# Attention sums of a graph network: self loop, own row and input added by identity products in PSUM

### Which function is being tuned?

```python
h = jnp.maximum(_layernorm(x, axis=-1), 0.0)          # then h @ W.T, (n, H, HD)
src, dst = edges and one self loop for every node
alpha = leaky_relu(a_src[src] + a_dst[dst], 0.2)
e = jnp.exp(alpha - segment_max(alpha, dst)[dst])
e = e / segment_sum(e, dst)[dst]
out = segment_sum(h[src] * (e[:, :, None] + 1.0), dst)
x = x + out
h = jnp.maximum(_layernorm(x, axis=-1), 0.0)          # into the relational layers
```

### What does the change do?

The self loop, the own row and x are no longer added by VectorE. The own row is stored next to the source row in one buffer (`both`), both are weighted in one pass over twice the rows, and the own row's weighted columns, weight and plain columns are put into PSUM by a product with an identity whose element of slot 0 is zero (`ident0`); x is added to the plain columns in the same way. The segment product accumulates on top. Columns stand as weighted row, weights, plain row. Row g\*384 + 3p + j of a table now belongs to slot p of tile j in group g, where it was g\*384 + 128j + p, so a partition's three rows lie side by side; this holds for the tables of every stage. The loads run three and four groups ahead, and the order of work within a step is set anew. The stage that streams the nodes is not touched but for the tables' rows.

```diff
+WEIGHTED, PLAIN = 0, D + HEADS
+TINY = 1.0e-30
+ROUND = 3
...
-        l0 = [sb(f"l0{u}", [P, G, 3 * D]) for u in range(SLOTS_G)]
-        msg0 = [sb(f"msg0{u}", [P, G, SEG]) for u in range(2)]
-        den, rden, pself = (sb(n_, [P, G, HEADS]) for n_ in ("den", "rden", "pself"))
+        both = [sb(f"both{v}", [P, G, 2, SEG]) for v in range(ROUND)]
+        weights = sb("weights", [P, NT * 2 * HEADS])
+        rden = sb("rden", [P, G, HEADS])
 
...
-        zsum, t_nbr, t_own, t_att, *t_sum = free[2 * SLOTS_G:]
+        zsum, own_x = free[2 * SLOTS_G], hdst[0:ROUND]
...
-            return t.rearrange("(j p) f -> p j f", p=P)
+            return t.rearrange("(p j) f -> p j f", j=G)
...
+        def pair_rows(table, g):
+
+            return table[bass.ds(g * (G * P), G * P), :].rearrange("(p j) (k f) -> p j k f", j=G, k=2)
+
...
-            def b_load(g, u):
-                sp.dma_start(l0[u][:, :, 0:2 * D], slot_rows(l0_tab, g)).then_inc(b_ld[u], 16)
-                sp.dma_start(l0[u][:, :, 2 * D:3 * D], slot_rows(xd_tab, g)).then_inc(b_ld[u], 16)
-                sp.dma_start(same[u][:, :, :], slot_rows(same_tab, g)).then_inc(b_ld[u], 16)
-
...
+            def row_load(place):
+                g, u, _ = place
+                if is_group(g):
+                    wait(sp, b_seg, G * (g - ROUND + 1))
+                    sp.dma_start(both[u % ROUND][:, :, :, PLAIN:], pair_rows(l0_tab, g)).then_inc(b_row[u % ROUND], 16)
+                    sp.dma_start(own_x[u % ROUND][:, :, :], slot_rows(xd_tab, g)).then_inc(b_row[u % ROUND], 16)
+
+            def same_load(place):
+                g, u, _ = place
+                if is_group(g):
+                    wait(sp, b_seg, G * (g - SLOTS_G + 1))
+                    sp.dma_start(same[u][:, :, :], slot_rows(same_tab, g)).then_inc(b_ld[u], 16)
+
...
+            def b_step(g, u, i):
+                row_load(at_group(g, u, i, ROUND))
+                same_load(at_group(g, u, i, ROUND + 1))
+                x1_store(at_group(g, u, i, 0))
+                h_store(at_group(g, u, i, -2))
+            steps(sp, b_step, ROUND + 1, 4)
...
-            nc.gpsimd.iota(slot_row[:, :], [[P, NT]], base=N, channel_multiplier=1).then_inc(s_iota, 1)
+            nc.gpsimd.iota(slot_row[:, :].rearrange("p (g j) -> p g j", j=G), [[G * P, GROUPS], [1, G]], base=N, channel_multiplier=G).then_inc(s_iota, 1)
...
-            def plain(g, u, i):
-                act.wait_ge(b_ld[u], 48 * (i + 1))
-                wait(act, b_seg, G * (g - 1))
-                nc.scalar.copy(msg0[u % 2][:, :, D:2 * D], l0[u][:, :, 0:D]).then_inc(b_plain, 1)
...
+            def carry(place, j):
+                g, u, _ = place
+                if is_group(g):
+                    if j == 0:
+                        act.wait_ge(b_msg, g + 1)
+                    if j == 0 and isinstance(g, int) and g == 0:
+                        held = no_carry[:, :]
+                    else:
+                        act.wait_ge(b_seg, G * g + j)
+                        held = psum[(G * u + j - 1) % UG][0:1, 0:SEG]
+                    nc.scalar.copy(both[u % ROUND][0:1, j, 0, :], held).then_inc(b_carry, 1)
+
...
+            order.mark(nc.vector.tensor_copy(ident0[:, :], ident[:, :]))
+            order.wait()
+            nc.vector.memset(ident0[0:1, 0:1], 0.0)
...
-            def weigh(g, u, i):
-                w = logit[:, bass.ds(g * (G * HEADS), G * HEADS)].rearrange("p (g h) -> p g h", h=HEADS)
-                dve.wait_ge(b_ld[u], 48 * (i + 1))
-                wait(dve, b_seg, G * (g - 1))
-                nc.vector.tensor_tensor(heads(msg0[u % 2][:, :, 0:D]), heads(l0[u][:, :, 0:D]), per_head(w), ALU.mult)
-                nc.vector.tensor_copy(msg0[u % 2][:, :, 2 * D:SEG], w).then_inc(b_msg, 1)
-                nc.vector.tensor_tensor(t_sum[u % 2][:, :, :], l0[u][:, :, D:2 * D], l0[u][:, :, 2 * D:3 * D], ALU.add).then_inc(b_plus, 1)
-
...
+            def weigh(place):
+                g, u, i = place
+                if is_group(g):
+                    v = u % ROUND
+                    w = weights[:, bass.ds(g * (G * 2 * HEADS), G * 2 * HEADS)].rearrange("p (t h) -> p t h", h=HEADS)
+                    rows = both[v][:, :, :, :].rearrange("p j k f -> p (j k) f")
+                    dve.wait_ge(b_row[v], 32 * (SLOTS_G // ROUND * i + u // ROUND + 1))
+                    wait(dve, b_seg, G * (g - ROUND + 1))
+                    nc.vector.tensor_tensor(heads(rows[:, :, 0:D]), heads(rows[:, :, PLAIN:]),
+                                            w.unsqueeze(3).broadcast_to([P, 2 * G, HEADS, HD]), ALU.mult)
+                    nc.vector.tensor_scalar(rows[:, :, D:PLAIN], w, TINY, None, ALU.max).then_inc(b_msg, 1)
...
+            def summed(u):
+                w = u % 2
+                return banks[:, G * w:G * (w + 1), :]
+
+            def shares(place):
+                g, u, _ = place
+                if is_group(g):
                     if not (isinstance(g, int) and g + 1 >= GROUPS):
-                        weigh(g + 1, (u + 1) % SLOTS_G, i + (u + 1) // SLOTS_G)
                         dve.wait_ge(b_carry, G * (g + 1) + 1)
                     dve.wait_ge(b_seg, G * (g + 1))
-                    sums = banks[:, G * w:G * (w + 1), :]
-
-                    ins = nc.vector.tensor_tensor(den[:, :, :], sums[:, :, 2 * D:SEG], w_own, ALU.add)
-                    ins.then_inc(b_den, 1)
-                    dve.wait_ge(b_plus, g + 1)
-                    nc.vector.tensor_tensor(t_nbr[:, :, :], t_sum[w][:, :, :], sums[:, :, D:2 * D], ALU.add).then_inc(b_nbr, 1)
-                    dve.wait_ge(b_den, g + 1)
-                    nc.vector.reciprocal(rden[:, :, :], den[:, :, :]).then_inc(b_rden, 1)
-                    if not (isinstance(g, int) and g == 0):
-                        scale_first(g - 1, 1 - w)
+                    nc.vector.reciprocal(rden[:, :, :], summed(u)[:, :, D:PLAIN]).then_inc(b_rden, 1)
+
+            def attended(place):
+                g, u, i = place
+                if is_group(g):
                     dve.wait_ge(b_rden, g + 1)
-                    nc.vector.tensor_tensor(pself[:, :, :], w_own, rden[:, :, :], ALU.mult).then_inc(b_pself, 1)
-                    nc.vector.tensor_tensor(heads(t_att[:, :, :]), heads(sums[:, :, 0:D]), per_head(rden[:, :, :]), ALU.mult)\
+                    wait(dve, b_st[u], 32 * i)
+                    wait(dve, b_h, g - SLOTS_G + 1)
+                    nc.vector.tensor_tensor(heads(x1e[u][:, :, :]), heads(summed(u)[:, :, 0:D]), per_head(rden[:, :, :]), ALU.mult)\
                         .then_inc(b_att, 1)
-                    dve.wait_ge(b_pself, g + 1)
-                    nc.vector.tensor_tensor(heads(t_own[:, :, :]), heads(l0[u][:, :, D:2 * D]), per_head(pself[:, :, :]), ALU.mult)\
-                        .then_inc(b_own, 1)
+
+            def add_plain(place):
+                g, u, _ = place
+                if is_group(g):
                     dve.wait_ge(b_att, g + 1)
-                    nc.vector.tensor_tensor(t_nbr[:, :, :], t_nbr[:, :, :], t_att[:, :, :], ALU.add).then_inc(b_nbr, 1)
-                    if not (isinstance(g, int) and g == 0):
-                        scale_second(g - 1, 1 - w)
-                    dve.wait_ge(b_nbr, 2 * g + 2)
-                    wait(dve, b_st[u], 32 * i)
-                    nc.vector.tensor_tensor(x1e[u][:, :, :], t_own[:, :, :], t_nbr[:, :, :], ALU.add).then_inc(b_x1, 1)
+                    nc.vector.tensor_tensor(x1e[u][:, :, :], x1e[u][:, :, :], summed(u)[:, :, PLAIN:SEG], ALU.add).then_inc(b_x1, 1)
+
...
-            def b_body(i):
-                for u in range(SLOTS_G):
-                    g = SLOTS_G * i + u
-                    pe.wait_ge(b_ld[u], 48 * (i + 1))
-                    wait(pe, b_x1, g - 1)
-                    for j in range(G):
-                        pe.wait_ge(b_carry, G * g + j + 1)
-                        nc.tensor.matmul(psum[G * (u % 2) + j][:, 0:SEG], same[u][:, j, :], msg0[u % 2][:, j, :],
-                                         start=True, stop=True).then_inc(b_seg, 1)
-            turns(pe, b_body, L_TURNS)
+            def own_terms(place, j):
+                g, u, i = place
+                if is_group(g):
+                    v, at = u % ROUND, psum[G * (u % 2) + j]
+                    if j == 0:
+                        pe.wait_ge(b_msg, g + 1)
+                        pe.wait_ge(b_row[v], 32 * (SLOTS_G // ROUND * i + u // ROUND + 1))
+                        wait(pe, b_x1, g - 1)
+                    nc.tensor.matmul(at[:, 0:SEG], ident0[:, :], both[v][:, j, 1, :], start=True, stop=False)
+                    nc.tensor.matmul(at[:, PLAIN:SEG], ident0[:, :], own_x[v][:, j, :], start=False, stop=False)
+
+            def segments(place, j):
+                g, u, i = place
+                if is_group(g):
+                    if j == 0:
+                        pe.wait_ge(b_ld[u], 16 * (i + 1))
+                    pe.wait_ge(b_carry, G * g + j + 1)
```

(143 more changed lines are left out.)

### What did one profiled run look like?

How to read it: one execution, slowest core, us unless ns; L and a number is a source line. 1 busy time by engine, 2 the same in 40 slices (tenths; PEclk the granted TensorE clock), 3 DMA queues, 4 the chain that set the end, 5 groups by cost and what they waited for, 6 DMA issues and landing times.

```text
span 2599.0 us, 50415 instructions
## 1 busy us (share of the span) xinstructions
PE 2029.4 (78%) x10205; PEld 1364.1 (52%) x10205; DVE 1944.0 (75%) x6447; ACT 1463.1 (56%) x4070; POOL 1572.8 (61%) x1591
## 2 busy tenths in 40 slices
PE   5878788888888881566666799998999887767774
PEld 3666566666666661222222566665666554444443
DVE  7766777788788767899999688876888765555554
ACT  4766777788788770455554455555555443333332
POOL 3555556656666667777100666637666377777776
PEclk9988999999999995555555899999999998888887
DMA  5999999888888883577765666646666453344442
GB/s 160 219 209 209 230 233 219 244 239 239 244 252 246 246 220 104 135 206 207 211 201 160 166 171 173 172 128 173 172 171 174 134 152 111 114 121 119 122 120 59
DMA packets 610348, 466.58 MB, mean 180 GB/s; under 512 B 60613, under 2 KB 528766, under 8 KB 610272
## 3 DMA queue, kind: packets, MB, share of 16 engines
q1 hardware_dynamic: 559520, 391.44, 53.7%
q0 software_dynamic: 50752, 74.36, 12.7%
HBM read 249.74 MB, written 219.85 MB: 181 GB/s over the span
## 4 chain that ended last, share of the span: by engine, by line
PE 32%; POOL 22%; issue 15%; DVE 13%; DMA 12%; ACT 5%; SPq 1%; DVEq 0%; POOLq 0%; ACTq 0%
PE banks L1294 14%; POOL xg L492 8%; POOL hT_all L492 6%; POOL out L498 6%; DMA xg<-in_x,dstg_i 5%; PE banks L1269 4%; DMA xn<-in_x 4%; PE banks L1306 4%; PE banks L1307 4%; ACT ah L566 3%; PE banks L1284 2%; PE banks L1285 2%; DMA hT_all<-h_tab,src_row 2%; DVE stats L808 2%; POOL place_tab L498 2%
## 5 line engine op out<-in xcount | busy, mean ns | idle before, releaser
L492 POOL DMA_INDIRECT hT_all<-h_tab,src_row x594 | 580.8, 978 | 504.6 <-SPq L293 256.2
L1083 DVE SCALAR_TENSOR_TENSOR msg<-banks,coef,msg 128x128 f32<-128x128 f32 x1782 | 599.9, 348 | 340.5 <-ACT msg L732 240.4
L1294 PE MATMUL banks<-basis_sb,pairT 128*128 128x512 f32 x1188 | 645.0, 627 | 0.0
L1306 PEld LDWEIGHTS banks<-wl,pairT 128*128 128x128 f32 x1188 | 231.2, 198 | 315.8 <-issue 181.5
L732 ACT ACTIVATE msg<-banks,coef 128x128 f32<-128x128 f32 x594 | 218.3, 368 | 308.4 <-PE banks L1294 307.9
L1269 PE MATMUL banks<-msg,same 128*128 128x260 f32 x396 | 243.8, 719 | 132.5 <-ACT msg L685 132.5
L492 POOL DMA_INDIRECT xg<-in_x,src_i x198 | 192.1, 970 | 252.7 <-ACT ah L566 188.6
L1183 PE MATMUL banks<-hT_all,wl 128*128 128x512 f32 x392 | 218.8, 641 | 104.1 <-DVE hT_all L874 102.7
L723 ACT COPY pairT<-banks 128x255 f32<-128x255 f32 x594 | 217.0, 365 | 134.5 <-PE banks L1285 132.7
L492 POOL DMA_INDIRECT src_row<-place_tab,src_i x198 | 203.9, 1030 | 70.5 <-issue 64.4
L1269 PEld LDWEIGHTS banks<-msg,same 128*128 128x128 f32 x396 | 98.9, 310 | 277.1 <-ACT msg L685 254.7
(11 more groups left out here) (160 smaller groups left out, 4127.7 us busy)
## 6 DMA issues: line engine op xcount, KB each, us to landing
same<-same_tab SPq DMA_DIRECT2D x264, 192.0 KB, 3.8
l_tab<-e SPq DMA_DIRECT2D x132, 192.0 KB
l<-l_tab SPq DMA_DIRECT2D x66, 384.0 KB, 3.4
xn<-in_x SPq DMA_DIRECT2D x98, 256.0 KB
h_tab<-h0n SPq DMA_DIRECT2D x98, 256.0 KB
h_tab<-h2n SPq DMA_DIRECT2D x98, 256.0 KB
h_tab<-h1n SPq DMA_DIRECT2D x98, 256.0 KB
out<-on SPq DMA_DIRECT2D x98, 256.0 KB
```

The source lines that it names most:

```text
L492: nc.gpsimd.indirect_dma_start(out=rows, out_offset=None, in_=table, in_offset=bass.IndirectOffsetOnAxis(ap=index, axis=0)).then_inc(ready ...
L1083: nc.vector.scalar_tensor_tensor(out=msg[j % UG][:, :], in0=psum[2 + j % 3][:, b * D:(b + 1) * D], scalar=coef[:, l, bass.ds(LG * i + j, 1 ...
L1294: nc.tensor.matmul(psum[2 + j % 3][:, :], pairT[j % UG][:, P:2 * P], basis_sb[:, l, :], start=True, stop=True)\
L1306: nc.tensor.matmul(at, pairT[j % UG][:, 0:P], wl[:, l, :], start=True, stop=False)
```

### How long did it take before?

| quantity | value |
|---|---|
| median of three runs | 2594.08 us |
| lowest to highest | 2583.76 to 2595.09 us |
| profiled execution, its own time | 2600.84 us |
| span of the profiled execution | 2599.0 us |
| busy share of the span: PE, DVE, ACT, POOL | 78%, 75%, 56%, 61% |
| DMA queue of hardware descriptors, share of 16 engines | 53.7% |
| TensorE granted clock, mean | 0.868 |

### What happened to the run time?

Faster: a run takes 3.0% less time than it did.

| | before | after |
|---|---|---|
| median | 2594.59 us | 2514.99 us |
| lowest to highest | 2583.76 to 2601.03 us | 2513.1 to 2523.33 us |
| span of the profiled execution | 2599.0 us | 2521.5 us |
| first to last segment product | 369.8 us | 294.7 us |
| the same, a group of three tiles | 5.60 us | 4.47 us |

The ratio of after to before is 0.9702, 95% interval 0.9681 to 0.9722: 3.0% faster. The kernel before was measured once more for the comparison, hence the slightly other median. The spans differ by 77.5 us, and the attention sums alone by 75.1 us; the rest is spread thinly. From the last segment product to the relational layers' first product by the loop weights 25.3 us became 22.9 us, those layers took 1127.0 and then 1124.5 us from first to last such product, and the stage before the sums 1 us more.

A forecast was written before the change was run, and what follows sets the result against it. VectorE was taken to bound the attention sums; 5.6 to 4.4 us a group over 66 groups gives 79 us, longer packets 10 us, so 2594 - 89 = 2505 us, range 2450 to 2570, provided TensorE's clock rises.

The forecast's parts named there:

- VectorE bounds the stage before: Attention-sum stage, 370 us or 5.6 us a group: VectorE sets the pace, busy 93 of 100 us, TensorE 65 us.
- VectorE's work falls to about 3.8 us a group: Attention sums: VectorE loses four wide passes of about 0.55 us each and two small ones, leaving about 3.8 us a group.
- The doubled weighting pass: Attention sums, VectorE: weighting twice the rows in one pass was estimated to add 0.45 us.
- TensorE needs at most 3.8 us a group at full clock: Attention sums: 648 product columns a tile need at most 1.28 us, 3.8 us a group, priced from the relational layers.
- The clock rises: Attention sums: the added products fill TensorE's gaps and lift its granted clock from 0.50; a condition of the forecast.
- 4.4 us a group: Attention sums: TensorE and VectorE come to about the same length, 4.4 us a group, 79 us less over 66 groups.
- one uncovered gap of the carry: Attention sums: new products cover all but one gap where a product waits for ScalarE's carry copy, some 0.6 us.
- Longer packets take 10 us from all stages: Transfers of all stages: grouped slot rows make packets three times as long in many transfers, put at 10 us.
- The way to the other side: Attention sums: clock stays at 0.50, products take 7.6 us a group, kernel ends at 2716 us; slower had chance 0.10.

### Why was the prediction right?

The forecast was 2505 us, 2450 to 2570; measured were 2515 us. The main cause of the outcome: the change takes passes off VectorE, which bounded the attention sums (its work there fell from 344 to 233 us), and the products that it gives TensorE instead lift TensorE's clock from 0.50 to 1.00, so that the chain in which each product waits for ScalarE's copy of the last one's sum does not take over. The stage fell from 369.8 to 294.7 us. Its length over 66 groups of three tiles, by what was changed ("VectorE relieved" stands for all of the change but the identity products):

| first to last segment product | TensorE's clock 0.50 | clock 1.00 |
|---|---|---|
| all VectorE passes of before | 369.8 us (before) | 368.1 us (before, with useless products on TensorE) |
| VectorE relieved | 334.8 us (after, without identity products) | 290.4 us (after, with useless products); 294.7 us (after) |

- **VectorE bounds the stage before: right.** It was busy 93 of 100 us, and with TensorE's clock raised to 1.00 by useless products the kernel took the same time, ratio 0.9995 (0.998 to 1.001).
- **VectorE's work falls to about 3.8 us a group: right, on the safe side.** Its busy time in the stage fell from 344 to 233 us, 5.2 to 3.5 us a group. The sum comes to 3.8 us because it starts from the stage's 5.6 us a group and not from VectorE's own 5.2 us. The doubled weighting pass was put at 0.45 us more and cost 0.40 us (558 to 958 ns).
- **TensorE needs at most 3.8 us a group at full clock: right.** It was busy 251 us in the stage, 3.8 us a group, and 239 us, 3.6 us a group, with the loads issued six groups ahead. The price per column, taken from a relational layer in which TensorE had no gaps, carried over.
- **The clock rises: right, and worth more than the forecast said.** It was named as the condition of the forecast, because of the added products; that the old products alone would have become the limit at the low clock was not said, and the rise is half of the gain. Without the identity products the clock stayed at 0.50, one product followed the other through ScalarE's copy every 1.69 us, 5.07 us a group, and the kernel was only 1.3% faster (ratio 0.9872). With useless products put there instead, TensorE had more to do and the stage lost another 44 us. The argument for the rise was weak, though: it compared the busy share of the stage, 65%, with 74% at a clock of 0.86 in the last layer. The run without identity products was 73% busy at 0.50, and the kernel before with useless products 68% busy at 1.00, so the busy share did not tell the level. The Trainium skill, "TensorE: Matmul & The Clock Gate", section "Why this matters for your kernels", advises to keep TensorE continuously busy for throughput; the runs agree, since products put into the gaps took the clock from 0.50 to 1.00.
- **4.4 us a group: measured 4.47 us, for partly another reason, so that the closeness is partly luck.** The forecast put the time above 3.8 us down to one uncovered gap of the carry, ScalarE's copy between two products, and had no term for the loads. The change issues the loads of a group's rows three groups ahead, where the kernel before issued them six ahead and VectorE never waited for one in this stage. The trace of after showed VectorE waiting 44.5 us in all for x's rows, whose load was the largest piece of the chain of waits (26.7% from 1100 to 1300 us). With the loads six groups ahead in place of three the stage took 269.2 us, 4.08 us a group, and there TensorE's products (89%) and the carry copy (9%) made up the chain. So the gap of the carry, some 0.4 us by the copy's share of that chain, costs less than the 0.6 us allowed for it, and the shorter lead of the loads costs some 0.4 us a group: with six groups ahead the stage's gain is 101 us in place of 75.
- **Longer packets take 10 us from all stages: wrong.** This term is most of the difference between 2505 and 2515 us: the stage gave 75 of the 79 us forecast for it, and by the spans of the profiled executions the rest of the kernel gave 2 us in place of 10. The new order of rows alone, in the kernel before, gave a ratio of 0.9987 (0.9972 to 1.0002), where 10 us would be 0.996, with 374 in place of 610 thousand packets; the old order put back into the kernel after left its stage at 295.3 us against 294.7 us. The DMA engines were busier for it, 0.94 against 0.81 at 267 and 261 GB/s, but the time was not: what shortened the waits for rows was to issue their loads earlier. The Trainium skill, "DMA: Bandwidth & Descriptors", section "Specifications", gives 512 B as the least transfer for line rate; that no time was gained beyond rows of 512 B agrees, while the busy share, higher at 512 B for about the same rate, does not show it.
- **The way to the other side, 2716 us with the clock at 0.50 under the added products, did not occur.** No run held the low clock under these products through the stage, so its price was not tried.

### What carries over to other kernels?

Before relieving the engine that bounds a stage, price the next limit in the state in which it will run: here the chain of products and carries stood at 5.07 us a group behind VectorE's 5.60 us, because TensorE ran at its low clock, and relief alone could give 35 us. Work moved onto an engine that idles between dependent steps can pay twice, by what it takes away elsewhere and by the clock that it brings; a run with useless products prices the second part by itself. When a change rearranges buffers, compare how far ahead each load is issued before and after, counted up to the instruction that first reads it: here the change cut six groups to three, which left about one group's time before the weighting and cost 25 us. Look at that before counting packets.

### What did the runs show of the hardware that was not expected?

TensorE stayed at 0.50 through a stage in which its records filled 73 of 100 us (120 records, two a product, each product waiting for a copy of 365 ns), and held 1.00 in one where they filled 68 of 100 us (315 records). Records are longer at the low clock, 706 against 385 ns for the same 260 columns, so busy shares at the two levels are not to be compared.

The load of 192 KB of x's rows took about 5 us on the chain (its longest pieces were 4.9 to 5.4 us), while the DMA share was 0.81. Issued three groups ahead, at 4.47 us a group, it was not early enough. VectorE reads it two groups before its products, and SyncE issues it behind two stores and the load of the source rows: in the step shown with the profile after, the last product ended at 1199.5 us and the load was issued at 1201.4 us. From 1060 to 1340 us SyncE's queue waited 79 us for VectorE's sums before the first of these stores. Whether issuing the loads ahead of the stores would do as much as more buffers was not tried.
